# The last layer's gather adds onto the edge features by itself

### What is the reference?

```python
def _L3_gnn_ref(x, edge_index, edge_attr, W1, b1, gamma, beta, W2, b2):
    src = edge_index[0]
    dst = edge_index[1]
    msg = jax.nn.relu(x[src] + edge_attr)
    aggr = jax.ops.segment_sum(msg, dst, num_segments=x.shape[0])
    h = x + aggr
    ...

h = jnp.maximum(_layernorm(x, axis=-1), 0.0)
x = x + _L3_gnn_ref(h, edge_index, edge_attr_128, L3_gnn_W1, ...)
```

### Which lines change?

In the last layer the gather writes with an accumulating DMA (`compute_op=ALU.add`) straight onto the high half of the slot, where the edge features are. GpSimd therefore waits for the slot's edge features to have landed (`ring_in`) in place of VectorE's addition of five groups earlier. VectorE only makes the one-hot; its addition and the semaphore `e_added` are gone, and ScalarE's ReLU waits for the gather itself. The number of gathers, their rows and bytes, the ring and the loads of the edge features stay.

```diff
@@ gpsimd
+            def gather_onto_edges(k, j, first):
+                if j % RING == 0:
+                    hold(pool, sem("idx_staged"), STAGES + 2 * k + j // RING + 1, "pool")
+                hold(pool, sem(f"ring_in{j % RING}"), BODIES * 16 + slot_uses(k, j) * 16 * U, "pool")
+                for u in range(U):
+                    i = j % RING * U + u
+                    pool.indirect_dma_start(gath[:, i, D:2 * D], None, h3_rows[:, :],
+                                            bass.IndirectOffsetOnAxis(ap=idx_stage[:, j // RING, i:i + 1], axis=0),
+                                            compute_op=ALU.add).then_inc(sem(f"gathered{j % RING}"), 16)
...
             pool.wait_ge(sem("table_stored"), 10 * 16)
-            gather(1, h3_rows, D, sem("e_added"))
+            over_groups(pool, gather_onto_edges)
@@ vector
-            def add_edges(k, j, first):
+            def mark_edges(k, j, first):
                 g = k * UNROLL + j
                 if not (first and j < RING):
                     hold(v, sem("e_summed"), g + 1 - RING, "v")
                 make_onehot(onehot[:, j % RING, :], g, sem("e_onehot"))
-                v.wait_ge(sem(f"gathered{j % RING}"), all_gathered(1, k, j))
-                v.wait_ge(sem(f"ring_in{j % RING}"), BODIES * 16 + slot_uses(k, j) * 16 * U)
-                v.tensor_tensor(ring[j % RING], ring[j % RING], gath_lo[j % RING], ALU.add).then_inc(sem("e_added"), 1)
-            over_groups(v, add_edges)
+            over_groups(v, mark_edges)
@@ scalar
             def relu_edges(k, j, first):
-                stage_in(k, j, first, sem("e_added"))
-                a.wait_ge(sem("e_added"), k * UNROLL + j + 1)
+                stage_in(k, j, first, sem("e_relu"))
+                a.wait_ge(sem(f"gathered{j % RING}"), all_gathered(1, k, j))
                 a.activation(ring[j % RING], ring[j % RING], ACT.Relu).then_inc(sem("e_relu"), 1)
```

### What did one profiled run look like?

The page is one execution under the profiler, slowest core; times in us unless marked ns, Lnnn a source line. Parts: engine busy times, 40 slices in busy tenths (PEclk is TensorE's granted clock), DMA queues, the critical chain, the costliest instruction groups (busy, mean ns, idle before and its releaser), DMA issues.

```text
span 2169.2 us, 32334 instructions
## 1 busy us (share of the span) xinstructions
PE 1361.1 (63%) x8095; PEld 1147.3 (53%) x8096; DVE 1189.8 (55%) x2886; ACT 515.1 (24%) x1010; POOL 942.8 (43%) x964
## 2 busy tenths in 40 slices
PE   4554899986566666666528877589944444344445
PEld 2333788876454454545427764589933333333333
DVE  5755788856554444444588896687742233332234
ACT  1233333334111111111104875300011111111112
POOL 1000000003777777777806510100057777777773
PEclk9555899997655555555558998899955555555556
DMA  3112555523555555555514861024434333333332
GB/s 87 65 50 83 172 165 171 167 66 119 147 157 158 159 156 155 156 158 157 153 32 124 254 178 46 1 76 143 128 105 106 104 105 106 105 101 106 106 105 65
DMA packets 283027, 260.23 MB, mean 120 GB/s; under 512 B 34018, under 2 KB 260662, under 8 KB 282678
## 3 DMA queue, kind: packets, MB, share of 16 engines
q1 hardware_dynamic: 245846, 168.61, 25.6%
q0 software_dynamic: 37088, 90.44, 16.5%
HBM read 188.77 MB, written 70.15 MB: 119 GB/s over the span
## 4 chain that ended last, share of the span: by engine, by line
POOL 19%; PE 15%; issue 8%; DVE 7%; ACT 1%; POOLq 0%; DMA 0%; DVEq 0%; ACTq 0%
POOL gath L591 19%; PE ps L1965 5%; PE ps L1726 5%; DVE scratch L1192 1%; PE ps L1739 1%; PE ps L1944 1%; PE ps L1937 1%; DVE stat L698 1%; DVE qkv L417 0%; DVE key L1183 0%; PE ps L1928 0%; PE ps L1612 0%; DVE score L1192 0%; PE ps L1656 0%; DVE mv L701 0%
## 5 line engine op out<-in xcount | busy, mean ns | idle before, releaser
L591 POOL DMA_INDIRECT gath<-qv_rows,idx_stage x440 | 425.2, 966 | 641.0 <-DMA qv_rows<-qkv 507.3
L591 POOL DMA_INDIRECT gath<-h_rows,idx_stage x440 | 419.2, 953 | 357.9 <-DMA h_rows<-h 224.1
L1726 PE MATMUL ps<-onehot,gath 128*128 128x128 f32 x880 | 227.8, 441 | 329.3 <-DVE onehot L720 220.5
L1726 PEld LDWEIGHTS ps<-onehot,gath 128*128 128x128 f32 x880 | 195.9, 328 | 361.8 <-issue 361.8
L1394 DVE TENSOR_TENSOR gath<-gath 128x512 f32<-128x512 f32 x110 | 77.3, 702 | 389.1 <-DMA gath<-h_rows,idx_stage 389.1
L1875 PE MATMUL ps<-qkv,hT 128*128 x880 | 221.6, 432 | 83.8 <-ACT hT L1510 83.5
L720 DVE TENSOR_SCALAR onehot<-iota_node,dloc 128x128 f32<-128x128 f32 x1124 | 251.9, 295 | 19.3 <-PE ps L1726 17.0
L1875 PEld LDWEIGHTS ps<-qkv,hT 128*128 128x128 f32 x880 | 191.1, 320 | 124.7 <-issue 124.4
L1161 DVE TENSOR_TENSOR hT<-ps,gath 128x512 f32<-128x512 f32 x110 | 76.1, 692 | 270.6 <-issue 203.3
L1612 PE MATMUL ps<-ident,onehot 128*128 128x128 f32 x444 | 120.7, 426 | 125.8 <-DVE onehot L720 125.8
L1487 ACT ACTIVATE qkv<-ps 128x800 uint16 x152 | 127.2, 837 | 266.7 <-PE ps L1805 266.7
(11 more groups left out here) (295 smaller groups left out, 1702.0 us busy)
## 6 DMA issues: line engine op xcount, KB each, us to landing
gath<-sums_rows SPq DMA_DIRECT2D x200, 200.0 KB, 2.9
sums_rows<-qkv SPq DMA_DIRECT2D x152, 200.0 KB, 1.9
v_park<-gath SPq DMA_DIRECT2D x110, 256.0 KB, 3.2
gath<-v_park SPq DMA_DIRECT2D x110, 256.0 KB, 3.9
gath<-in_edge_attr SPq DMA_DIRECT2D x440, 64.0 KB
gath<-qv_rows,idx_stage POOLq DMA_INDIRECT x440
gath<-h_rows,idx_stage POOLq DMA_INDIRECT x440
qv_rows<-qkv SPq DMA_DIRECT2D x5, 640.0 KB, 3.5
```

What stands on the lines that cost most here:

```text
L591: pool.indirect_dma_start(gath[:, i, 0:width], None, table[:, :], bass.IndirectOffsetOnAxis(ap=idx_stage[:, j // RING, i:i + 1], axis=0)). ...
L1726: i = pe.matmul(acc[:, bass.DynSlice(at[u], P)], m if by_feature else o, o if by_feature else m, start=False, stop=False, skip_group_check ...
```

### How fast was the old version?

| | us |
|---|---|
| time, median of 3 runs | 2173.46 (2172.95 to 2174.35) |
| profiled execution, time | 2171.2 |
| its span in the profile | 2169.2 |
| busy over the span: PE (TensorE matmul) | 1361.1 (63%) |
| DVE (VectorE) | 1189.8 (55%) |
| POOL (GpSimd) | 942.8 (43%) |
| ACT (ScalarE) | 515.1 (24%) |

### Faster or slower?

The edit cost 12.4% of the run time.

| | before | after |
|---|---|---|
| time, median of 4 runs each, us | 2173.2 (2170.17 to 2174.35) | 2440.59 (2439.43 to 2444.88) |
| ratio, 95% interval | | 1.1237 (1.1223 to 1.1251) |
| profiled execution: time, span, us | 2171.2, 2169.2 | 2439.49, 2437.7 |
| POOL busy, us | 942.8 | 1210.5 |
| DVE busy, us | 1189.8 | 1121.0 |

The kernel became 267.4 us, or 12.4%, slower. GpSimd's busy time grew by 267.7 us, and VectorE's fell by 68.8 us without any gain.

What follows compares the result with a forecast made beforehand. GpSimd's back-to-back gathers were taken to bound the kernel where the change acts. 2173.5 + 5 - 0.7 gave about 2178 us, before any longer gather issue; the forecast was 2179 us, range 2173 to 2285 us.

Steps and rivals of the forecast that it cites:

- the term for the price of the accumulating gather: Last layer's edge pass: likeliest unchanged; if the 0.94 us lengthens by a tenth to a quarter, 41 to 103 us more.
- the rest of the change: Start and end of the last layer's edge pass: first gather about 5 us later, 0.7 us less behind the final gather.
- "slower": Whole kernel: slower than before by over 0.2%, given chance 0.65.
- the later start: Start of the edge pass: first gather waits for four edge-feature loads, 2.5 us of issues and 2 us landing, about 5 us.
- a second read to be prepared for each row: GpSimd's accumulating gather: preparing this read might lengthen its 0.94 us by a tenth to a quarter.
- That GpSimd bounds the pass: Last layer's edge pass: 440 gathers issued one after another at about 1.25 us, 550 us, waiting for no other engine.
- The room on the DMA engines: Edge pass: gathers take 20.8%, edge loads 18.4% of DMA engines; adding gathers bind only at 3.9 times today's packet time.
- The start and the end: Edge pass: first gather starts about 5 us later; the last addition's 0.7 us behind the final gather goes.

### Why was the prediction wrong?

**The main cause.** An indirect gather of 128 rows takes GpSimd 0.94 us in its plain form and 1.54 us in its accumulating form, and GpSimd sets the pace of the last layer's edge pass. 440 times 0.60 us is 264 us of the 267 us measured (2173.2 to 2440.6 us). It was shown from both sides: with the accumulation alone taken out of the changed kernel the gather took 0.95 us and the kernel 2175.7 us, 1.0006 times the time of before (0.9995 to 1.0018); with the accumulation alone put into the kernel before the gather took 1.55 us and the kernel 2456 us, 15 us more than the changed kernel, as 68 of its gathers started inside an addition of VectorE and were held for 21 us.

**The step that failed** is the term for the price of the accumulating gather. The forecast was 2179 us, 2285 us at the most, against 2440.6 us measured. The prediction took an unchanged price of the gather as the likeliest case, and gave its range only a tenth to a quarter more of 0.94 us, 41 to 103 us over the pass. The measured addition is 64% of it. No row of the kernel before had a duration for an accumulating gather, and the prediction filled the gap with a small number in place of a wide one. It had the multiplier in hand: 440 gathers back to back, so that each 0.1 us is worth 44 us, ten times the 4.3 us (5 less 0.7) that it reckoned for the rest of the change. The range should have followed the one term that nobody had measured. That "slower" had the chance of 0.65 and came true is half luck: one of its two reasons, the later start, brought nothing that can be measured, and the other, the price, was given less than even weight and at most 0.24 us.

**Its picture of the price was also off.** It thought of a second read to be prepared for each row. With half of the rows the accumulating form was still 0.52 us dearer (1.417 against 0.901 us), with all of them 0.60 us (1.545 against 0.944 us): by an estimate from these two points 0.17 us of the 0.60 us go with the rows and 0.43 us do not. With half the bytes per row it stayed at 1.545 us and the kernel at 2437.5 us. What GpSimd does in the fixed part wasn't found; with two of every four gathers accumulating, the plain ones between them were only 0.04 us longer, so it is no state that one instruction leaves to the next.

**That GpSimd bounds the pass was right**, and with it that taking 110 additions of 0.69 us off VectorE brings nothing. VectorE's busy time over the kernel fell by 69 us, and it waited longer. In the changed kernel, too, no gather after the first group waited for an edge load longer than the 0.30 us of issue.

**The room on the DMA engines was judged rightly.** The packets of the gathers filled 20.8% of the engines' time at one gather per 1.25 us, and fill 29.5% at one per 1.85 us: 29.5 x 1.85 / (20.8 x 1.25) = 2.1 times the time per gather, in 144 packets where there were 32. The prediction had allowed 3.9 times before they would bind. From the last gather's end to the instruction that waits for its rows it is 1.68 us, where it was 1.63 us. The Trainium skill (Collectives: The Full Stack, "The bandwidth ceiling: the fold count and why AG ≠ RS ≠ AR") says of the adding step of a ring collective that it reads two sources with a read descriptor for each, and so pushes twice the read traffic. The 2.1 times are in line with that, but no run here tells the second read from the smaller packets. GpSimd's time, which decided here, followed the rows only for the smaller part.

**The start and the end were right in size, and one effect was missed.** With a plain gather in the new order the first gather started 4.96 us later against SyncE's first load (5 us predicted), and 0.80 us went behind the last gather (0.7 predicted). But the net was not 4.3 us. The first gather of the kernel before took 2.34 us, because it started at 1586.36 us inside a long addition of VectorE (1584.35 to 1587.83 us, 1.47 us left). Starting later it missed that addition and took 0.98 us, 1.36 us less, and the other 439 gathers took 1 us less in all. By these terms 1.9 us are left; the kernel measured 0.3 us more than before (-1.1 to +3.9 us by its interval), nothing that can be told from zero.

### What carries over to other kernels?

Before moving an addition into the DMA that brings the data, look who issues that DMA and whether this engine sets the pace. Here it removed work from an engine with 3.5 us to spare per group and put 2.4 us per group (4 x 0.60) on the one with none. Where a change gives a new form to an instruction that runs hundreds of times back to back on the bounding engine, its duration in that form is the whole prediction: without a row for it, the range must be as wide as that unknown times the count.

### What did the runs show of the hardware?

- An accumulating indirect gather of 128 rows occupies GpSimd 1.54 us, a plain one 0.94 us; with 64 rows 1.42 and 0.90 us. Rows of 256 and 512 bytes cost the same in the accumulating form (1.545 us each), and rows of 512 and 1024 bytes in the plain one (0.944 and 0.946 us). The Trainium skill (DMA: Bandwidth & Descriptors, "Anatomy of one DMA — SWDGE (gpsimd) path") calls the generation of descriptors small, with many of them before the cost shows. The plain gathers agree, 0.04 us for 64 rows more; the accumulating ones take 0.13 us for 64 rows more, and beside the rows an estimated 0.43 us more than the plain ones.
- An accumulating gather of 128 rows makes 144 DMA packets, a plain one of the same 64 KB makes 32, and the packets of one gather take 2.1 times the time of the DMA engines.
- A gather that starts while VectorE adds two SBUF operands is held for nearly the rest of the addition: 0.41 us with 0.54 us left, 0.11 us with 0.24 us left, 1.4 us with 1.47 us left. A gather already under way, or started within 0.04 us of the addition, is not. This was found in the trace of the kernel before with the accumulation alone put in, where 68 gathers were so held for 21 us. In the kernel before, only three gathers were held by the edge pass's additions, for 1.4 us in all. In the second layer of that trace a gather that started inside a long product of two SBUF operands took 3.95 us, while one that started inside a product with one operand in PSUM, 0.50 us of it left, kept its 0.94 us, and nine more did so.
- The Trainium skill (SBUF — State Buffer, "SBUF: two separate sides") states that VectorE and GpSimd share a port pair, that whichever starts first has it for its whole instruction, and that a VectorE instruction with two SBUF inputs takes it against a GpSimd one that reads SBUF. The traces agree where VectorE starts first. They don't where the gather does: an addition that started 0.15 us into a gather of 1.54 us took its usual 0.69 us, and additions that a gather followed within 0.04 us took at most 0.08 us more. So the gather did not keep VectorE waiting for its whole instruction.
